# Projections of a graph attention layer in four 64x64 tiles of the TensorE array instead of one 128x128 block

## What was changed

`w_node` becomes 65 columns wide: each half of the partitions holds one head's weights and its source-term column. Where one matmul multiplied 128 rows by a block-diagonal 128x130 or 128x128 matrix, four now multiply 64 by 64: partition half `i` is the head (even or odd), column half `j` is the half of the output rows. Even heads go to one PSUM bank and odd heads to the next. The residual add reads the two banks in two instructions; in the node pass there were two already, split by the first and last three pairs of heads, in the edge stage there was one. Three waits of TensorE in front of the projections become `hold`s, a wait followed by an increment of a semaphore that nobody reads. The source terms' copy and the mean follow the new layout.

```diff
-PAIR = 2 * D + 2
+HEAD = D + 1
+QUARTERS = ((0, 0), (1, 0), (0, 1), (1, 1))
...
-        w_node = sb("w_node", [P, C, PAIR])
+        w_node = sb("w_node", [P, C, HEAD])
...
+        def w_res_of(i):
+            return w_node[D * i:D * i + D, 0, 0:D]
...
             def proj_ps(t):
                 at = 2048 + (t % 2) * 1024
-                return psum[:, at:at + 1024].rearrange("p (b w) -> p b w", b=2)[:, :, 0:3 * PAIR].rearrange(
-                    "p b (c w) -> p b c w", w=PAIR)
+                return psum[:, at:at + 1024].rearrange("p (i w) -> p i w", i=2)[:, :, 0:C * HEAD].rearrange(
+                    "p i (c w) -> p i c w", w=HEAD)
...
-                        wait(pe, terms_used, 2 * S * lap + t - 1)
+                        hold(pe, terms_used, 2 * S * lap + t - 1)
                         ps = proj_ps(t)
                         for c in range(C):
-                            last = nc.tensor.matmul(ps[:, c // 3, c % 3, :], xT[:, t % 2, c * P:(c + 1) * P],
-                                                    w_node[:, c, :], start=True, stop=True)
+                            for i, j in QUARTERS:
+                                at, to = slice(D * i, D * i + D), slice(D * j, D * j + D)
+                                last = nc.tensor.matmul(ps[to, i, c, :], xT[at, t % 2, c * P + D * j:c * P + D * j + D],
+                                                        w_node[at, c, :], start=True, stop=True)
                         last.then_inc(proj_ready, 1)
...
-                            nc.vector.tensor_copy(terms[:, s, j, :].rearrange("p (b c w) -> p b c w", b=2, c=3),
-                                                  ps[:, :, :, 2 * D:PAIR]).then_inc(terms_used, 1)
-                            for b in range(2):
-                                cut = slice(b * (F // 2), (b + 1) * (F // 2))
+                            nc.vector.tensor_copy(terms[:, s, j, :].rearrange("p (c i) -> p i c", i=2),
+                                                  ps[:, :, :, D]).then_inc(terms_used, 1)
+                            for i in range(2):
                                 last = nc.vector.scalar_tensor_tensor(
-                                    out=res[:, s, j, cut].rearrange("p (c w) -> p c w", c=3),
-                                    in0=ps[:, b, :, 0:2 * D], scalar=0.0,
-                                    in1=xin[:, s, j, cut].rearrange("p (c w) -> p c w", c=3),
-                                    op0=ALU.max, op1=ALU.add, accum_out=part[:, s, j, b:b + 1])
+                                    out=res[:, s, j, :].rearrange("p (c i e) -> p i c e", c=C, i=2)[:, i],
+                                    in0=ps[:, i, :, 0:D], scalar=0.0,
+                                    in1=xin[:, s, j, :].rearrange("p (c i e) -> p i c e", c=C, i=2)[:, i],
+                                    op0=ALU.max, op1=ALU.add, accum_out=part[:, s, j, i:i + 1])
...
-            proj = psum[:, 0:F]
+            proj = psum[:, 0:1024].rearrange("p (i w) -> p i w", i=2)[:, :, 0:C * D].rearrange("p i (c e) -> p i c e", c=C)
...
                     def project_node(b):
-                        wait(pe, res_set, b.n)
+                        hold(pe, res_set, b.n)
                         for c in range(C):
-                            nc.tensor.matmul(proj[:, c * P:(c + 1) * P], xdT[:, b.s, c * P:(c + 1) * P],
-                                             w_node[:, c, 0:P], start=(c % 4 == 0), stop=False)
+                            for i, j in QUARTERS:
+                                at, to = slice(D * i, D * i + D), slice(D * j, D * j + D)
+                                nc.tensor.matmul(proj[to, i, c, :], xdT[at, b.s, c * P + D * j:c * P + D * j + D],
+                                                 w_res_of(i), start=(c == 0), stop=False)
 
                     def project_sums(b):
-                        pe.wait_ge(aggT_set, b.n + 1)
+                        hold(pe, aggT_set, b.n + 1)
                         for c in range(C):
-                            last = nc.tensor.matmul(proj[:, c * P:(c + 1) * P], aggT[:, b.q, c * P:(c + 1) * P],
-                                                    w_agg[:], start=False, stop=(c in (3, C - 1)))
+                            for i, j in QUARTERS:
+                                at, to = slice(D * i, D * i + D), slice(D * j, D * j + D)
+                                last = nc.tensor.matmul(proj[to, i, c, :], aggT[at, b.q, c * P + D * j:c * P + D * j + D],
+                                                        w_agg[at, at], start=False, stop=(c == C - 1))
                         last.then_inc(proj_done, 1)
...
-                        nc.vector.scalar_tensor_tensor(out=res2[:, b.s, :], in0=proj, scalar=0.0, in1=xd[:, b.s, :],
-                                                       op0=ALU.max, op1=ALU.add, accum_out=part2[:, b.s, :]
-                                                       ).then_inc(res_set, 1)
+                        for i in range(2):
+                            last = nc.vector.scalar_tensor_tensor(
+                                out=res2[:, b.s, :].rearrange("p (c i e) -> p i c e", c=C, i=2)[:, i],
+                                in0=proj[:, i], scalar=0.0,
+                                in1=xd[:, b.s, :].rearrange("p (c i e) -> p i c e", c=C, i=2)[:, i],
+                                op0=ALU.max, op1=ALU.add, accum_out=part2[:, b.s, i:i + 1])
+                        last.then_inc(res_set, 1)
...
```

More of the change, by code:

```diff
@@ L129, in _ @@
                     nc.vector.tensor_copy(w_node[0:D, c, 0:D], res_fc[0:D, :]).then_inc(s_wset, 1)
-                    nc.vector.tensor_copy(w_node[D:P, c, D:2 * D], fc_res[D:P, :]).then_inc(s_wset, 1)
+                    nc.vector.tensor_copy(w_node[D:P, c, 0:D], fc_res[D:P, :]).then_inc(s_wset, 1)
                 dve.wait_ge(s_u, 1)
@@ L134, in _ @@
                         h, half_rows = 2 * c + i, slice(i * D, (i + 1) * D)
-                        nc.vector.tensor_copy(w_node[half_rows, c, 2 * D + i:2 * D + i + 1], ups[half_rows, h:h + 1]
+                        nc.vector.tensor_copy(w_node[half_rows, c, D:HEAD], ups[half_rows, h:h + 1]
                                               ).then_inc(s_uc, 1)
@@ L402, in gnn_program @@
             junk2 = buf("junk2", [P, 2, F])
-            part2 = buf("part2", [P, R, 1])
+            part2 = buf("part2", [P, R, 2])
             negmean2 = buf("negmean2", [P, R, 1])
@@ L738, in add_up @@
                         dve.wait_ge(res_set, b.n + 1)
-                        nc.vector.tensor_scalar(negmean2[:, b.s, :], part2[:, b.s, :], -1.0 / F, None, ALU.mult
+                        nc.vector.tensor_scalar(negmean2[:, b.s, :], part2[:, b.s, 0:1], part2[:, b.s, 1:2],
+                                                -1.0 / F, ALU.add, ALU.mult
                                                 ).then_inc(mean_set, 1)
```

## The computation

```python
def _L0_gnn_ref(h, W_fc, attn_l, attn_r, W_res, src, dst):
    H, D = 12, 64
    hh = h.reshape(n, H, D)
    ft = jnp.einsum('nhd,ed->nhe', hh, W_fc)
    a1 = jnp.einsum('nhd,hd->nh', ft, attn_l)
    a2 = jnp.einsum('nhd,hd->nh', ft, attn_r)
    e = jax.nn.leaky_relu(a1[src] + a2[dst], negative_slope=0.2)
    m = jax.ops.segment_max(e, dst, num_segments=n)
    ee = jnp.exp(e - m[dst])
    denom = jax.ops.segment_sum(ee, dst, num_segments=n)
    alpha = ee / denom[dst]
    agg = jax.ops.segment_sum(alpha[:, :, None] * ft[src], dst, num_segments=n)
    res = jnp.einsum('nhd,ed->nhe', hh, W_res)
    return jax.nn.relu((res + agg).reshape(n, H * D))
x = _layernorm(x + _L0_gnn_ref(x, W_fc, attn_l, attn_r, W_res, src, dst), axis=-1)
```

## The kernel as it stood

| | |
|---|---|
| time, median of 3 runs | 2087.31 us (2086.57 to 2088.46) |
| profiled execution | 2088.2 us, span 2086.0 us |
| TensorE matmul busy | 1977.1 us (95%) |
| VectorE, ScalarE, GpSimd busy | 1528.9, 1205.4, 1336.6 us |
| node pass, 50 to 780 us: share of the DMA engines, rate | 1.01, 394 GB/s |
| node pass, time from issue to landing of a 768 KB load and store (median) | 7.4 and 5.1 us |
| edge stage, 1200 to 1900 us: share of the DMA engines, rate | 0.66, 194 GB/s |
| same stretch, GpSimd idle ahead of its transfers and its power function | 137.8 us (37.6 + 35.3 + 35.0 + 28.7 + 1.2) |
| granted TensorE clock, both stretches | 1.00 of 2.4 GHz |

### Its profile

How to read it: one execution, slowest core, us unless ns; L and a number is a source line. 1 busy time by engine, 2 the same in 40 slices (tenths; PEclk the granted TensorE clock), 3 DMA queues, 4 the chain that set the end, 5 groups by cost and what they waited for, 6 DMA issues and landing times.

```text
span 2086.0 us, 62919 instructions
## 1 busy us (share of the span) xinstructions
PE 1977.1 (95%) x19296; PEld 1898.1 (91%) x19296; DVE 1528.9 (73%) x5017; ACT 1205.4 (58%) x2087; POOL 1336.6 (64%) x1696
## 2 busy tenths in 40 slices
PE   6999999999999995999999999999999999999994
PEld 6999999999999995898999998999999998999984
DVE  5888888888888885667767767767766766776763
ACT  4888888888888884444444444444444444444441
POOL 2444444444444445688888878888888887888852
PEclk9999999999999997999999999999999999999997
DMA  6999999999999997555556666666666666666631
GB/s 238 365 398 396 396 394 398 398 394 396 398 394 397 397 396 258 154 151 164 171 171 185 185 175 190 195 186 196 199 189 196 204 190 193 205 199 193 207 118 43
DMA packets 172737, 535.82 MB, mean 257 GB/s; under 512 B 57851, under 2 KB 86173, under 8 KB 172692
## 3 DMA queue, kind: packets, MB, share of 16 engines
q1 hardware_dynamic: 118420, 325.42, 43.3%
q0 software_dynamic: 54272, 209.83, 31.4%
HBM read 326.57 MB, written 235.18 MB: 269 GB/s over the span
## 4 chain that ended last, share of the span: by engine, by line
issue 27%; POOL 26%; PE 4%; POOLq 2%; DVE 1%; ACT 1%; DMA 0%; ACTq 0%; DVEq 0%
POOL xs L530 9%; POOL out_dram L566 8%; POOL xd L530 3%; POOL rstd L559 3%; POOL edge_terms L530 2%; PE psum L605 1%; PE psum L580 1%; PE psum L611 1%; POOLq L57 1%; POOLq L530 1%; PE psum L590 0%; ACT xdT L688 0%; DMA xd<-in_x_dram,idx 0%; POOLq L58 0%; DVE res L728 0%
## 5 line engine op out<-in xcount | busy, mean ns | idle before, releaser
L237 PE MATMUL psum<-w_node,xT 128*128 128x130 f32 x4704 | 592.9, 276 | 2.2 <-DVE res L295 2.2
L237 PEld LDWEIGHTS psum<-w_node,xT 128*128 128x128 f32 x4704 | 559.1, 191 | 2.4 <-issue 2.4
L356 POOL TENSOR_SCALAR negmean<-part 128x1 f32<-128x1 f32 x392 | 202.7, 517 | 404.6 <-DVE res L295 403.4
L683 ACT COPY aggT<-psum 128x768 f32<-128x768 f32 x201 | 160.6, 799 | 511.9 <-PE psum L580 455.1
L265 ACT ACTIVATE junk<-res,negmean 128x768 f32<-128x768 f32 x392 | 368.2, 939 | 116.5 <-POOL negmean L356 116.5
L295 DVE SCALAR_TENSOR_TENSOR res<-psum,xin 128x384 f32<-128x384 f32 x784 | 401.4, 548 | 0.0
L605 PE MATMUL psum<-w_node,xdT 128*128 128x128 f32 x2412 | 313.8, 280 | 34.6 <-DVE res L728 34.4
L825 DVE TENSOR_SCALAR res<-res,negmean,rstd 128x768 f32<-128x768 f32 x201 | 127.9, 679 | 288.7 <-POOL rstd L559 288.7
L605 PEld LDWEIGHTS psum<-w_node,xdT 128*128 128x128 f32 x2412 | 286.8, 193 | 56.8 <-DVE res L728 56.8
L248 PE MATMUL psum<-ident,xin 128*128 128x128 f32 x2352 | 322.4, 274 | 11.1 <-DMA xin<-in_x_dram 11.1
L611 PE MATMUL psum<-w_agg,aggT 128*128 128x128 f32 x2412 | 312.5, 280 | 0.0
(11 more groups left out here) (84 smaller groups left out, 2275.8 us busy)
## 6 DMA issues: line engine op xcount, KB each, us to landing
xin<-in_x_dram SPq DMA_DIRECT2D x196, 768.0 KB, 7.4
out_dram<-res SPq DMA_DIRECT2D x195, 768.0 KB, 5.1
dst_row<-in_dst_rows_dram SPq DMA_DIRECT2D x100, 128.0 KB, 4.8
apart<-apart_rows SPq DMA_DIRECT2D x402, 3.0 KB
xd<-in_x_dram,idx POOLq DMA_INDIRECT x201
out_dram<-res,out_idx POOLq DMA_INDIRECT x201, 4.1
passed_terms<-wmd SPq DMA_DIRECT2D x200, 0.2 KB
edge_terms<-source_terms,idx POOLq DMA_INDIRECT x196
```

The lines of the kernel that those rows point to most:

```text
L237: last = nc.tensor.matmul(ps[:, c // 3, c % 3, :], xT[:, t % 2, c * P:(c + 1) * P], w_node[:, c, :], start=True, stop=True)
L356: nc.gpsimd.tensor_scalar(negmean[:, s, j, :], part[:, s, j, 0:1], part[:, s, j, 1:2], -1.0 / F, ALU.add, ALU.mult).then_inc(mean_ready, 1)
```

## Forecast, written ahead of the run

It took TensorE to bound the node pass until VectorE, ScalarE (1.71 us a half) and DMA stop the gain, and GpSimd the edge stage. 2087 - 19 (node pass) - 3 (last levels) = about 2065 us, range 2025 to 2120.

## Measured

The edit cost 5.4% of the run time.

The kernel after takes 2199.5 us (median; 2194.86 to 2207.75), the kernel before 2087.86 us: a ratio of 1.054, 95% interval 1.0507 to 1.0573, so it is slower by 112 us. Both stages lose. The last projection of the node pass starts at 828.8 us instead of 806.7 (22 us); the edge stage takes 1319.1 us from its first to its last node projection (866.5 to 2185.6 us), before 1226.6 us (844.8 to 2071.4 us), which is 92.5 us more.

A forecast was written before the change was run, and what follows sets the result against it.

The forecast's parts named there:

- The narrow tiles run side by side: Node pass: 48 short matmul records, four at a time, take about 0.67 us per half of 128 rows instead of 1.34.
- strongest counter-case: Node pass: TensorE issues 96 records at 15.8 ns each, 0.17 us more per half, 67 us in all, about 2154 us.
- Nothing either way: Edge stage: faster projections only lengthen TensorE's waits and the extra residual add runs beside them; no gain or loss.
- GpSimd bounds the edge stage: Edge stage: GpSimd's 562 us busy and 138 us of gaps between transfers make up the whole 700 us.
- The 19 us that it expected to gain in the node pass: Node pass: 2.5% of some 785 us gained, as projections shorten until VectorE, ScalarE and DMA engines stop it.
- a few per cent more: Node pass: the extra expected from DMA engines already occupied all the time at 394 GB/s.
- The last levels: End of the kernel: a serial chain through TensorE that may give some 3 us.

## Review

### Why the prediction was wrong

It forecast 2065 us with a range of 2025 to 2120, and the kernel takes 2199.5 us.

**The narrow tiles run side by side as it said, but not quite as fast.** It put the projection of a half (128 rows) in the node pass at 0.67 us instead of 1.34 us; it took 0.86 us up to the next transposes. With the transposes and 0.17 us ahead of the projections, where a `hold` now stands, TensorE needs about 1.64 us of a half, where the prediction had 1.35 to 1.5 us. Its strongest counter-case, that instructions can't be issued faster than one per 15.8 ns, was wrong as a mechanism: 96 records went by in 0.86 us, 9.0 ns each. The direction of that counter-case came true by another cause.

**"Nothing either way" in the edge stage was the step that failed: this stage alone lost 92.5 us, most of the 112 us.** The prediction held that GpSimd bounds this stage, so that faster projections would only lengthen TensorE's waits. It looked there at the time of the instructions and not at how many of them one turn of the loop holds. One turn of TensorE's loop in the edge stage, four pairs of blocks, went from 976 to 2128 records of weight loads and matmuls. The main cause of the measured outcome is that this longer body is fetched again in every turn of the loop: instruction packets rose from 25 to 257, 10 of them in a turn, TensorE stood for 5.1 to 6.3 us at the returns, and came out of a stop at a granted clock of 0.52 for some 5 us. A turn took 53.3 us in the mean instead of 48.2 us. With TensorE's loop written out in a straight line and all the narrow tiles kept, nearly as many packets were fetched (228), but the kernel took 2125.6 us, and the edge stage was 84 us shorter than with the loop. That is still 37.5 us more than the kernel before, most of it in the node pass. With the unchanged kernel's loop body made three times as long, and nothing else changed, packets rose to 117 and the time by 21 us, of which 20 us are stops at the return of the loop. With two 64x128 tiles in place of four 64x64 in the edge stage, 1360 records in a turn, packets fell to 42, the stops went, and the kernel took 2147.4 us although its projections took longer.

The Trainium skill, "Runtime: NRT & Kernel Launch", section "Instruction fetch mechanics", says that TensorE has 128 KiB for instructions (2048 of them), refilled in blocks of 16 KiB (256 of them), and that a taken branch to a target outside the current window of two such blocks forces a fetch before work goes on. The traces agree in kind: 4.21 MB in 257 packets is 16.4 KB each, and the stops lie at the return. They don't agree with a window of two blocks: bodies of 976 and 1360 records, more than two blocks of 256 hold, were not fetched again (11 and 13 packets between 900 and 2000 us). A body of 1840 records was (251 packets in the whole run). The measurement decides: the limit here lies between bodies of 1360 and 1840 records. These counts leave out the waits and register steps between the records, so that they can't be laid beside the 2048 exactly.

**That GpSimd bounds the edge stage was right, but only while TensorE keeps up.** Before, GpSimd's busy time and the gaps between its transfers filled the whole 700 us from 1200 to 1900 us, and TensorE had only 0.4 us free in a pair of 12 us. So whatever GpSimd waits is lost, and time that the shorter projections free later on TensorE doesn't bring it back. After, a stop of about 6 us in every fourth pair, with half the clock behind it, makes the residual add late that frees a buffer of gathered rows: GpSimd waited 39.8 us for it in these 700 us, where it did not wait for it before, and was busy 525 us instead of 562.

**The 19 us that it expected to gain in the node pass became a loss of 22 to 31 us.** This is the second step that failed. The pass ended 22 us later in the profiled execution of the kernel after, and up to 31 us later in other runs with the same code for it; with the change in the node pass alone the kernel took 2115.25 us against 2088.12 us. The prediction saw that the DMA engines were occupied all the time at 394 GB/s, and still counted on a few per cent more. They gave 383 GB/s: TensorE finished early and waited for its load, 0.73 us at a time in the mean (122.8 us in 168 waits), and a block of 256 rows went from 4.00 to 4.14 us. When the loads were issued a block earlier and the stores put off, the wait for loads went and one for the stores took its place, at 385 GB/s and 4.09 us a block. That the transfers are the limit is what this points to, but it is not shown; why they move 3% less when TensorE is faster stays open. It isn't a lack of capacity at all times: between 100 and 140 us of the same execution they moved 418 GB/s.

**The last levels**, a serial chain at the end of the edge stage, were put at 3 us of gain. The runs don't separate them from the rest of that stage.

### What to carry to other kernels

Count the instructions of a loop body before you cut an operation into more and shorter ones; a growth in the instruction queue's packets and stops by "issue" of the same length at the same line, once per turn, were the signs here that the body is fetched again. A straight-line form of the loop, on that one engine, is then a quick test; here it gave back 84 us of the edge stage's 92.5. In the node pass, where the DMA share was already 1.0, a faster TensorE bought only waiting, and the transfers' rate fell from 394 to 383 GB/s.

### What the runs showed of the hardware that was not expected

- In the edge stage, a projection in two 64x128 tiles for each pair of heads takes 1.36 to 1.48 us, one in four 64x64 tiles 0.75 to 1.03 us and one in a 128x128 block 1.34 to 1.44 us (medians, from the start of its group to the start of the next): tiles of 64 rows and all 128 columns gained nothing here.
- A stop at the return of the loop slowed what came behind it: after 6.29 us without work TensorE's granted clock was 0.52 for the next 5.2 us, and twelve records took 2.90 us instead of 1.58 us.
- The stop was 3.0 to 3.6 us where the loop projected in 128x128 blocks and 5.1 to 6.3 us where it projected in 64x64 tiles. No run shows why.
